# One unit of edges moved from the gathered to the sorted path of a graph layer: GATHERED 8 to 7, SORTED 17 to 18

## The chip, the cores and the metric

The kernel runs on one core of one Trainium2 chip. The metric is the device time of one execution in microseconds (us). The core has five engines that work side by side: TensorE (PE in the profile; its weight loads are PEld), VectorE (DVE), ScalarE (ACT), GpSimd (POOL) and SyncE (SP), which here only issues transfers.

## The reference

A graph layer with 12,500 nodes and 400,000 edges. `dst` is sorted; `src` is not.

```python
h = jnp.maximum(_layernorm(x, axis=-1), 0.0)        # (12500, 16)
h = h @ W_node.T
rf = edge_attr_64 @ W_review.T                      # (400000, 64) @ (64, 16)
m = (h[src] + rf) * edge_weight1
out = x + jax.ops.segment_sum(m, dst, num_segments=12500)
```

The sum over edges is linear, so the kernel first sums the raw 64 + 16 features of each edge, weighted, by destination node (into `acc`), and applies the two small weight matrices once at the end.

## The kernel before

**Units, lists, groups.** The 400,000 edges are 25 units of 16,000 edges: 125 tiles of 128 edges each. Five tiles (J = 5) make a group, so a unit is 25 groups. Every edge needs the row `h[src]` (16 values), and the kernel has two ways to bring it:

- *Gathered units* (`GATHERED = 8`, 200 groups in all, "P groups"). GpSimd issues one indirect DMA for each tile (line 574), so five for a group, into the slot of `vals_p` that the group uses; SyncE loads the 64 edge features beside it (line 441). There are `RP = 6` slots. GpSimd waits for the sum of group q - RP before it fills the slot again, and so does SyncE.
- *Sorted units* (`SORTED = 17`, 425 groups, "S groups"). VectorE sorts the 128 `src` of each tile of these units once at the start (a network of 28 stages, lines 762 and 763, over all sorted units at once). Then a unit is looked up with matmuls: for each of 128 ranks a one-hot matrix `hot` times a window of the table of `h`. That is 16 steps (`STEPS`) of 8 ranks, 64 matmuls a step (line 1162), 1024 a unit.

**The rounds.** The lookup of one unit is a round. A first round (before the loop) looks up sorted unit 0. A loop of `SORTED - 1` iterations looks up unit t + 1 and, in the same 16 steps, sums the 25 S groups of unit t, whose rows were looked up a round earlier (`SUMS` gives the one or two S groups of each of the steps 1 to 15). A tail after the loop sums the S groups of the last unit. P groups are sprinkled over the steps: at the steps in `FIRST_STEPS` in the first round, at those in `P_STEPS` in each loop round, one group a step. At the end of a round 16 transposes (line 1170, `turn_ranks`) turn the rows found, ScalarE (line 666) and VectorE (line 940, `split_ranks`) round them to two halves, and the next round begins.

**What a step holds on each engine, in program order.** TensorE: `look_up(step)` (64 matmuls, line 1162), `unsort` of the next step's S groups (line 1176), then `sum_p` if the step has a P group (20 matmul records, line 1186), then `sum_s` for its S groups (20 each, line 1196). `look_up(x)` waits for `chosen` of step x - 2, which VectorE gives.

VectorE, one step behind, for x = step - 1:

```python
copy_upper(u, x)     # line 874, waits for look_up(x)
make_hot(u, step)    # line 818, two instructions
copy_pair(u, x)      # line 880
add_of_p(x)          # line 924, only if x is in P_STEPS
copy_one(u, x)       # line 885
make_perm(t, step + 2)   # line 913
keep_valid(u, x)     # line 889, gives chosen
add_of_s(x, 0)       # line 932
# hits_p of step + 2: line 893, only if step + 2 is in P_STEPS
add_of_s(x, 1)
hits_s(t, step + 2)  # line 893
```

Each `add_p` and `add_s` first loads its destination window from `base_row` into a register. ScalarE weighs the hits (line 636: five instructions for each group, P or S), makes `rel_p` (line 640) and `rel_s` (646), and places the sorted rows (660).

**What sets the order.** The order is written out by hand in each engine's program; semaphores tie the engines together. There is no planner. The outermost loop (`Fori(0, end)`) is a repeat for inputs that a single pass can't cover; with these inputs it runs once.

Of the kernel before, what the change touches and what calls it, by code (L numbers as in the profile page):

```python
# [23 lines left out]

LISTS = 125
CHUNK = 25 * P
GATHERED = 8
SORTED = 17
GROUPS = LISTS // J


# [48 lines left out]
    return f if f < CUT else f - CUT + SECOND  # L80


RP = 6

P_STEPS = [2, 3, 4, 6, 7, 8, 9, 10, 12, 13, 14, 15]
FIRST_STEPS = [8, 9, 10, 11, 12, 13, 14, 15]
PER_STEPS = len(P_STEPS)
PER_FIRST = len(FIRST_STEPS)  # L90
SUMS = [[]] + [list(range(25 * (x - 1) // 15, 25 * x // 15)) for x in range(1, STEPS)]
PER_PHASE = PER_STEPS + GROUPS
assert PER_STEPS % RP == 0


def slot_of(q):
    return (q - PER_FIRST) % RP


def first_in(slot):  # L100
    return [q for q in range(RP) if slot_of(q) == slot][0]


def step_of(g):
    return [y for y in range(STEPS) if g in SUMS[y]][0]
# [13 lines left out]
def place_p(x):  # L119
    return P_STEPS.index(x) + sum(len(SUMS[y]) for y in range(x))  # L120


def place_s(g, last):
    return (0 if last else sum(y <= step_of(g) for y in P_STEPS)) + g


def bass_gnn_preln(
# [17 lines left out]
    NG = TILES // J  # L145
    NQ = GATHERED * GROUPS
    NSG = SORTED * GROUPS
    QT = GATHERED * LISTS
    NPAD = CHUNKS * P
    assert E == C * CHUNK and TILES == (GATHERED + SORTED) * LISTS and N == C * NP  # L150
    assert N <= NPAD <= N + WINDOW and NQ == (SORTED - 1) * PER_STEPS + PER_FIRST

    h_ext = nc.dram_tensor("h_ext", (2 * NPAD, H), F32, kind="Internal").ap()
    low_dram = nc.dram_tensor("low_dram", (1, SORTED * P * LISTS + 4), F16, kind="Internal").ap()
    base_dram = nc.dram_tensor("base_dram", (2, NG), F32, kind="Internal").ap()
# [19 lines left out]
    with ExitStack() as ctx:  # L175
        def sb(name, shape, dt=F32):
            return ctx.enter_context(nc.sbuf_tensor(name, shape, dt))
# [9 lines left out]
        idx_t = sb("idx_t", [P, QT], I32)  # L187
        pos_t = sb("pos_t", [P, SORTED, LISTS, 2], F16)
        digit0 = sb("digit0", [C, SORTED, P], U8)
        digit_now = sb("digit_now", [C, SORTED, P], U8)  # L190
# [22 lines left out]

        key_a = src_f[:, GATHERED * P:].rearrange("p (u j) -> p u j", j=P)
        by_rank_raw = sb("by_rank", [P, max(LISTS * H, SORTED * P)])
# [16 lines left out]

        vals_p = sb("vals_p", [P, RP, J, F])
        sel_p = sb("sel_p", [P, RP, J, WINDOW])
        hit_p = sb("hit_p", [P, RP, J, WINDOW], F16)

# [124 lines left out]
        PARTS = 4  # L361
        idx_parts = [(k, min(PARTS, GATHERED - k)) for k in range(0, GATHERED, PARTS)]
        tile_parts = [(k, min(PARTS, 25 - k)) for k in range(0, 25, PARTS)]
# [43 lines left out]
        def _(sp):  # L407
# [3 lines left out]
            src_place = src_i.rearrange("p (u e) -> p u e", e=P)  # L411
            sp.dma_start(src_place[:, GATHERED:, :], src_tiles[:, GATHERED:, :]).then_inc(src_in, 16)
            sp.dma_start(src_place[:, 0:GATHERED, :], src_tiles[:, 0:GATHERED, :]).then_inc(rest_in, 16)
# [31 lines left out]
            with sp.Fori(0, end) as ps:  # L445
# [12 lines left out]
                def low_ahead(u, x, next_u):  # L458

                    b = x // 2  # L460
                    sp.wait_ge(hot_in, ps * (SORTED * BLOCKS) + u * BLOCKS + b + 1)
                    sp.sem_inc(begun_sp, 1)
                    if b + 2 < BLOCKS:
                        load_low(u, b + 2, b % 2)
                    else:
                        load_low(next_u, b + 2 - BLOCKS, b % 2)

                def sums_p(q, slot):

                    sp.wait_ge(summed_p, ps * NQ + q + 1)  # L470
                    sp.sem_inc(begun_sp, 1)
                    load_p(q + RP, slot)
# [9 lines left out]
                for step in range(STEPS):  # L482
                    if step % 2 == 0:
                        low_ahead(0, step, 1)
                    if step in FIRST_STEPS:
                        q = FIRST_STEPS.index(step)
                        sums_p(q, slot_of(q))
                with sp.Fori(0, SORTED - 1) as t:
                    u_next = sp.snap((t + 2) % SORTED)
                    for step in range(STEPS):  # L490
                        if step % 2 == 0:
                            low_ahead(t + 1, step, u_next)
                        if step in P_STEPS:
                            q = PER_FIRST + P_STEPS.index(step)
                            sums_p(t * PER_STEPS + q, slot_of(q))
# [87 lines left out]
        def _(act):  # L583
# [49 lines left out]
            with act.Fori(0, end) as ps:  # L633
# [5 lines left out]
                def rel_of_p(q, slot):  # L639
                    nc.scalar.copy(rel_p[:, slot], rel_t[:, bass.ds(q * J, J)].unsqueeze(2).to_broadcast([P, J, 2])).then_inc(rel_p_in, 1)  # L640

                def rel_of_s(u, x):
                    n = len(SUMS[x])
                    if n:
                        rows = rel_t[:, bass.ds(u * LISTS + (QT + SUMS[x][0] * J), n * J)].rearrange("p (s j) -> p s j", j=J)
                        nc.scalar.copy(rel_s[:, slots_of(x)], rows.unsqueeze(3).to_broadcast([P, n, J, 2])).then_inc(rel_s_in, 1)
# [22 lines left out]
                for step in range(STEPS):  # L669
                    if step + 3 in FIRST_STEPS:  # L670
                        q = FIRST_STEPS.index(step + 3)
                        rel_of_p(q, slot_of(q))
                    if step + 3 >= STEPS:
                        rel_of_s(0, step + 3 - STEPS)
                    if step + 2 in FIRST_STEPS:
                        q = FIRST_STEPS.index(step + 2)
                        sel_of_p(q, slot_of(q))
                round_ranks(0)
                with act.Fori(0, SORTED - 1) as t:
                    for step in range(STEPS):  # L680
                        if step > 1:
                            place_h(t, step)
                        for x in ([2, 3] if step == 0 else [step + 3]):
                            if x in P_STEPS:
                                q = PER_FIRST + P_STEPS.index(x)
# [595 lines left out]
```

## Time and profile before

| | |
|---|---|
| median of 3 runs | 1648.47 us (1647.38 to 1648.49) |
| the profiled execution, its own time | 1648.47 us |
| its span, first to last instruction | 1646.7 us |
| busy: PE, PEld, DVE | 1328.9, 1281.1, 1348.2 us |
| busy: ACT, POOL | 920.1, 1054.8 us |
| gathers (line 574) | 1000, mean 1035 ns |
| mean granted clock of TensorE | 0.916 of full speed |

"Busy" is time in which an engine executes; register, branch and semaphore instructions are not in it. TensorE's matmuls are pipelined, so the records of neighbours overlap and the start of one to the start of the next is the true pace. A line of the profile is that of the kernel before. The releaser that a row names for an idle time is inferred from semaphores; "issue" means that nothing the profile shows was waited for.

### The profile page before, as it was taken

How to read it: one execution, taken by the hardware profiler on the slowest of the kernel's cores; microseconds unless marked ns; L12 is line 12 of the kernel's file. 1: busy time of each engine (PE TensorE's matmuls, PEld its weight loads, DVE VectorE, ACT ScalarE, POOL GpSimd, SP SyncE). 2: the span in 40 equal slices, each digit the busy share in tenths (PEclk: the TensorE clock that was granted, in tenths of full speed). 3: DMA queues.
4: the chain of work that ended last, by engine and by line, in shares of the span. 5: the costliest groups of instructions: out<-in, count | busy, mean ns of one | idle time of the engine just before them, and what ended most of it. 6: DMA issues, size and time to landing. Idle time of an engine off the chain costs nothing.

```text
span 1646.7 us, 90549 instructions
## 1 busy us (share of the span) xinstructions
PE 1328.9 (81%) x32456; PEld 1281.1 (78%) x32456; DVE 1348.2 (82%) x3199; ACT 920.1 (56%) x3935; POOL 1054.8 (64%) x1071
## 2 busy tenths in 40 slices
PE   0106999888989897979797979798989898898954
PEld 0106998888979797979797979797979888897943
DVE  7998888887878787878787878787878888887865
ACT  1112375666656565656565656565757565665653
POOL 3282577777777676767676767767676767676300
PEclk9657999998999999999898989998999999898966
DMA  3504446464646464646464646455555646464553
GB/s 117 102 5 98 112 114 149 110 148 113 144 109 152 106 147 119 140 112 140 111 141 120 146 115 141 113 135 133 127 140 121 146 103 149 115 143 106 150 87 57
DMA packets 510615, 199.07 MB, mean 121 GB/s; under 512 B 472703, under 2 KB 491828, under 8 KB 509868
## 3 DMA queue, kind: packets, MB, share of 16 engines
q1 hardware_dynamic: 475381, 182.82, 44.1%
q0 software_dynamic: 32000, 8.26, 5.8%
q8 instruction: 286, 4.69, 1.3%
q10 hardware_dynamic: 2737, 1.58, 0.5%
q14 instruction: 211, 1.73, 0.4%
HBM read 189.59 MB, written 2.95 MB: 117 GB/s over the span
## 4 chain that ended last, share of the span: by engine, by line
PE 40%; DVE 23%; issue 17%; DVEq 10%; ACT 8%; DMA 1%; ACTq 1%; SPq 0%
PE found L1162 26%; PE seg L1196 7%; DVEq L928 6%; ACT mid L636 4%; PE seg L1186 4%; DVE big L818 3%; DVE found L880 2%; DVE found L874 2%; DVE perm L913 2%; DVEq L920 2%; ACT sel_p L636 2%; DVE acc L932 1%; PE edge_h L1176 1%; DVE big L762 1%; DMA big<-in_src_dram 1%
## 5 line engine op out<-in xcount | busy, mean ns | idle before, releaser
L574 POOL DMA_INDIRECT vals_p<-h_ext,idx_t x1000 | 1034.7, 1035 | 429.1 <-issue 283.6
L1162 PE MATMUL found<-table,big 128*128 128x128 f16 (+5 forms) x17408 | 883.5, 214 | 71.9 <-DVE by_rank L940 29.4
L1162 PEld LDWEIGHTS found<-table,big 128*128 128x128 f16 x17408 | 841.5, 101 | 93.7 <-DVE by_rank L940 32.7
L636 ACT ACTIVATE mid<-mid,wgt_t 128x48 f32<-128x48 f16 x2125 | 504.5, 320 | 139.8 <-DVE mid L893 137.5
L636 ACT ACTIVATE sel_p<-hit_p,wgt_t 128x48 f32<-128x48 f16 x1000 | 246.8, 322 | 276.0 <-DVE hit_p L893 256.7
L818 DVE TENSOR_SCALAR big<-low_all,own 128x2004 f16<-128x2004 f16 x548 | 391.4, 756 | 3.2 <-ACT rel_t L594 3.2
L1196 PE MATMUL seg<-mid 128*49 128x48 f32 (+1 forms) x8500 | 250.3, 213 | 63.0 <-ACT mid L660 45.2
L1196 PEld LDWEIGHTS seg<-mid 128*49 128x49 f32 (+1 forms) x8500 | 226.2, 128 | 71.3 <-ACT mid L636 47.4
L932 DVE SCALAR_TENSOR_TENSOR acc<-seg,count_s,acc 113x48 f32 x425 | 114.0, 268 | 186.9 <-PE seg L1196 85.3
L913 DVE TENSOR_TENSOR perm<-edge_no,pos_t 128x1280 f16<-128x1280 f16 (+1 forms) x255 | 180.4, 707 | 0.0
L874 DVE COPY_PREDICATED found<-bits,found 125x512 f32<-125x512 uint8 (+3 forms) x255 | 144.3, 566 | 7.4 <-PE found L1162 7.3
L1186 PE MATMUL seg<-sel_p,vals_p 128*47 128x48 f32 (+1 forms) x4000 | 128.0, 210 | 0.0
L893 DVE TENSOR_TENSOR mid<-edge_no,rel_s 128x480 f16<-128x480 f16 (+1 forms) x255 | 92.2, 362 | 41.0 <-issue 41.0
L880 DVE COPY_PREDICATED found<-bits,found 125x256 f32<-125x256 uint8 x272 | 113.9, 419 | 2.5
L666 ACT CAST by_rank<-found 128x500 f16<-128x500 f32 x68 | 36.3, 583 | 134.2 <-PE found L1170 126.1
L1186 PEld LDWEIGHTS seg<-sel_p,vals_p 128*47 128x47 f32 (+1 forms) x4000 | 103.1, 117 | 7.0
L1176 PE MATMUL edge_h<-by_rank,perm 128*128 128x32 f16 x2125 | 93.6, 178 | 4.3 <-DVE perm L913 2.2
L660 ACT COPY mid<-edge_h 128x320 f32<-128x320 f32 (+1 forms) x255 | 91.9, 360 | 2.3 <-PE edge_h L1176 2.2
L885 DVE COPY_PREDICATED found<-bits,found 125x128 f32<-125x128 uint8 x272 | 80.5, 296 | 13.0 <-DVE found L880 1.2
L1176 PEld LDWEIGHTS edge_h<-by_rank,perm 128*128 128x128 f16 x2125 | 78.6, 97 | 6.1 <-DVE perm L913 2.6
L889 DVE TENSOR_TENSOR big<-found,valid 125x128 f32<-125x128 f32 x272 | 77.8, 286 | 1.9
L1170 PE MATMUL found<-ident,big 125*128 125x125 f32 x272 | 43.4, 326 | 42.2 <-DVE big L889 42.2
(136 smaller groups left out, 548.9 us busy)
## 6 DMA issues: line engine op xcount, KB each, us to landing
low_all<-low_dram SPq DMA_DIRECT2D x136, 501.0 KB
mid<-in_edge_attr_dram SPq DMA_DIRECT2D x425, 160.0 KB
vals_p<-in_edge_attr_dram SPq DMA_DIRECT2D x206, 160.0 KB
vals_p<-h_ext,idx_t POOLq DMA_INDIRECT x1000
big<-in_dst_dram SPq DMA_DIRECT2D x1, 1562.5 KB
big<-in_edge_weight_dram SPq DMA_DIRECT2D x1, 1562.5 KB
h_ext<-mid SPq DMA_DIRECT2D x2, 781.2 KB
big<-in_src_dram SPq DMA_DIRECT2D x1, 1062.5 KB
```

Of the source, the lines that this page charges most:

```text
L574: pool.indirect_dma_start(vals_p[:, slot_of(q), j, R:F], None, h_ext, bass.IndirectOffsetOnAxis(ap=idx_t[:, q * J + j:q * J + j + 1], axis=0),
L636: last = nc.scalar.activation(sel[:, j, :], hit[:, j, :], ACT.Copy, scale=wgt_t[:, bass.ds(tile + j, 1)])
L818: return nc.vector.tensor_scalar(hot[:, k, a, :], low_all[:, k, :], own[:, a:a + 1], None, ALU.is_equal)
L874: nc.vector.copy_predicated(rows_of(x, 0, WIDTH[x] - HALF), bit_of(x, 2, WIDTH[x] - HALF), rows_of(x, HALF, WIDTH[x])).then_inc(upper_in, 1)
L880: nc.vector.copy_predicated(rows_of(x, 0, 2), bit_of(x, 1, 2), rows_of(x, 2, 4)).then_inc(pair_in, 1)
L913: nc.vector.tensor_tensor(perm[:, slots_of(x)].rearrange("p s q (e i) -> p (s q) e i", i=2), edge_no[:].rearrange("p (e i) -> p e i", i=2) ...
L928: base = dve.value_load(base_row[0:1, bass.ds(u * GROUPS + (NQ + g), 1)], min_val=0, max_val=N)
L932: nc.vector.scalar_tensor_tensor(out=window, in0=seg_s(g), scalar=count_s[0:row_of(FS), 0:1], in1=window, op0=ALU.mult, op1=ALU.add).then_ ...
L1162: last = nc.tensor.matmul(found[x % 2][:, r * P:r * P + n], hot[:, x // 2 % 2, a, col:col + P], rows, start=(a == 0 and part == 0), stop=( ...
L1176: last = nc.tensor.matmul(edge_of(g)[:, q * 2 * H:(q + 1) * 2 * H], perm[:, g % RS, q, :], by_rank[:, g * J + q].rearrange("p i f -> p (i ...
L1186: last = nc.tensor.matmul(seg_p(x)[row_of(low):row_of(high - 1) + 1, :], vals_p[:, slot, j, low:high], sel_p[:, slot, j, :], start=(j == 0 ...
L1196: last = nc.tensor.matmul(seg_s(g)[row_of(low):row_of(high - 1) + 1, :], vals_s[:, g % RS, j, low:high], sel_s[:, g % RS, j, :], start=(j ...
```

## The change

One unit (125 tiles, 25 groups, 16,000 edges) goes from the gathered to the sorted path. The loop over rounds has 17 iterations where it had 16. 175 P groups are left, 10 in each loop round and 5 in the first (12 and 8 before), in 5 slots instead of 6.

```diff
-GATHERED = 8
-SORTED = 17
+GATHERED = 7
+SORTED = 18
 GROUPS = LISTS // J
...
-RP = 6
+RP = 5
...
-P_STEPS = [2, 3, 4, 6, 7, 8, 9, 10, 12, 13, 14, 15]
-FIRST_STEPS = [8, 9, 10, 11, 12, 13, 14, 15]
+P_STEPS = [2, 4, 5, 7, 8, 10, 11, 13, 14, 15]
+FIRST_STEPS = [11, 12, 13, 14, 15]
 PER_STEPS = len(P_STEPS)
 PER_FIRST = len(FIRST_STEPS)
```

All else follows from these constants: the arrays over sorted units (`key_a`, `key_b`, `node`, `temp`, 17 x 128 = 2176 elements a partition) grow to 18 x 128 = 2304, `idx_t` shrinks by 125 columns, and the semaphore counts change with them. The order of the code is not touched.

## Rows read from the trace of the kernel before

**Rows 1.** Part 1 of the page: busy time of each engine over the span.

```profile
PE 1328.9 (81%) x32456; PEld 1281.1 (78%) x32456; DVE 1348.2 (82%) x3199; ACT 920.1 (56%) x3935; POOL 1054.8 (64%) x1071
```

**Rows 2.** Busy time by stretch: stretch, its length, PE, PEld, DVE, ACT, POOL, clock, DMA.

```profile
714.00:800.00 86.00, 75.96 (x1909) 73.73 (x1908) 70.33 (x181) 52.77 (x232) 61.23 (x61) 0.96 0.55 129
...
146.80:203.10 56.30, 54.45 (x1184) 53.04 (x1184) 46.95 (x114) 10.60 (x48) 20.10 (x20) 0.97 0.35 97
```

**Rows 3.** Timeline of PE, the transposes that end a round: start, duration, instructions.

```profile
203.14 2.07 PE L1170 MATMUL found<-ident,big 125*128 125x125 f32 x16 [1.53 <-DVE big L889]
...
285.21 2.07 PE L1170 MATMUL found<-ident,big 125*128 125x125 f32 x16 [1.22 <-DVE big L889]
...
1571.26 3.16 PE L1170 MATMUL found<-ident,big 125*128 125x125 f32 x16 [2.62 <-DVE big L889]
```

**Rows 4.** Waits of DVE, the first over the whole run, two in 714 to 800.

```profile
DVE found L874 <- PE found L1162: 7.3, 11, 1.3
...
DVE acc L932 <- PE seg L1196: 5.4, 8, 1.0
...
DVE mid L893 <- issue: 3.0, 1, 3.0
```

**Rows 5.** Timeline of DVE, 764 to 786: marks of five neighbouring steps.

```profile
764.69 0.42 DVE L880 COPY_PREDICATED found<-bits,found 125x256 f32<-125x256 uint8 x1
...
766.19 0.28 DVE L889 TENSOR_TENSOR big<-found,valid 125x128 f32<-125x128 f32 x1
...
769.93 0.42 DVE L880 COPY_PREDICATED found<-bits,found 125x256 f32<-125x256 uint8 x1
...
773.42 0.69 DVE L874 COPY_PREDICATED found<-bits,found 125x512 f32<-125x512 uint8 x1
...
775.33 0.42 DVE L880 COPY_PREDICATED found<-bits,found 125x256 f32<-125x256 uint8 x1
...
779.75 0.41 DVE L880 COPY_PREDICATED found<-bits,found 125x256 f32<-125x256 uint8 x1
...
785.07 0.42 DVE L880 COPY_PREDICATED found<-bits,found 125x256 f32<-125x256 uint8 x1
```

**Rows 6.** Timeline of PE around the same steps.

```profile
766.19 0.64 PE L1186 MATMUL seg<-sel_p,vals_p 128*47 128x48 f32 x20
766.64 1.08 PE L1196 MATMUL seg<-mid 128*49 128x48 f32 x40
767.66 3.75 PE L1162 MATMUL found<-table,big 128*128 128x128 f16 x64
```

**Rows 7.** Groups of POOL by line, 285.2 to 1485.6: count, busy, mean, idle before.

```profile
L574 POOL DMA_INDIRECT vals_p<-h_ext,idx_t x850 | 867.4, 1020 | 333.0 <-issue 240.1 <-PE seg L1186 92.9
```

**Rows 8.** Timeline of PE in the first round.

```profile
184.25 0.64 PE L1186 MATMUL seg<-sel_p,vals_p 128*47 128x48 f32 x20
184.82 3.59 PE L1162 MATMUL found<-table,big 128*128 128x128 f16 x64
```

**Rows 9.** Groups of DVE by line and form: three of the stages before the first round.

```profile
L763 DVE TENSOR_TENSOR big<-by_rank 125x1088 f32<-125x1088 f32 x14 | 18.0, 1285 | 0.0
...
L743 DVE SCALAR_TENSOR_TENSOR big<-big,iota 125x2176 f32<-125x2176 f32 x1 | 2.4, 2427 | 0.0
...
L785 DVE TENSOR_SCALAR big<-big 125x2176 f32<-125x2176 f32 x1 | 1.3, 1295 | 0.0
```

**Rows 10.** Timeline of ACT at the start.

```profile
20.18 2.00 ACT L585 CAST big<-big 125x2176 f32<-125x2176 int32 x1 [18.08 <-DMA big<-in_src_dram]
```

**Rows 11.** Groups of DVE in 1544 to 1571 (no gathers left), then 628 to 713.3.

```profile
L818 DVE TENSOR_SCALAR big<-low_all,own 128x2004 f16<-128x2004 f16 x10 | 6.9, 736 | 0.0
...
L818 DVE TENSOR_SCALAR big<-low_all,own 128x2004 f16<-128x2004 f16 x32 | 23.0, 761 | 0.0
```

**Rows 12.** Groups of DVE by form, whole run: a P group's two instructions.

```profile
L893 DVE TENSOR_TENSOR hit_p<-edge_no,rel_p 128x240 f16<-128x240 f16 x200 | 56.3, 281 | 4.6 <-issue 4.6
...
L924 DVE SCALAR_TENSOR_TENSOR acc<-seg,count_p,acc 97x48 f32 x200 | 52.2, 261 | 13.4 <-issue 13.2
```

## The prediction

> **What bounds the kernel now.** I began with the shares of busy time [rows 1]. They decide nothing: DVE 82%, PE 81%, POOL 64%. So I took one loop round apart with the busy time by stretch [rows 2]: in 86 us PE works 76.0, DVE 70.3, ACT 52.8, POOL 61.2. PE looks like the bound. The next three views say otherwise.
>
> First, the period. The transposes that end a round start at 203.14, 285.21 and, after 15 more rounds, at 1571.26 [rows 3]. The first loop round is 82.07 us, the other fifteen (1571.26 - 285.21) / 15 = 85.74 each. The three parts around them are 146.8 us before the first round, 56.3 for the first round and 75.4 from the last transposes to the end of the span at 1646.7 [rows 3].
>
> Second, who waits inside a round. In the whole run DVE waited for a lookup 11 times, 7.3 us in all [rows 4], and I find all of those before the loop; in the loop not once. The line-932 waits in one round look like waits for PE's sums (5.4 us, 8 times). But the sums of a step end microseconds before DVE comes to add them; these idle times of about 0.67 us are what the register load before each add costs. Third, the timeline confirms it: PE's lookup of step 10 runs from 767.66 to 771.41 [rows 6], and DVE takes it up at 773.42 [rows 5], 2.0 us late. DVE's `keep_valid` of step 8 ends at 766.47 [rows 5], and the lookup of step 10 that needs it starts at 767.66 [rows 6], 1.2 us later. So neither waits for the other there, and of the two it is DVE that has the queue in front of it. At the round's end PE does stand still for DVE's last `keep_valid` (2.6 us in the last row of [rows 3]) and then DVE for its next iteration (3.0 us [rows 4]). Hence: **DVE's own instruction stream, gaps of register loads included, sets the round**, PE is close behind (about 1 us of slack), and POOL is far: 850 gathers took 867.4 + 240.1 us of issue gaps, 1.303 us each, and POOL idled another 92.9 us for slots [rows 7].
>
> **The change, part by part.**
>
> *One more loop round.* The loop has 17 iterations for 16, so one more period of 85.74 us. It brings 1024 lookup matmuls, 25 S groups and their loads; all of them are inside the measured period. +85.7.
>
> The period contains the 3.0 us at DVE's loop head [rows 4]; entering the loop, DVE does not pay it, and the first loop round is 3.67 us shorter [rows 3]. The Trainium skill (Runtime: NRT & Kernel Launch, section Instruction fetch mechanics) says that a taken branch outside the two resident blocks of code breaks the sequential prefetch and must fetch its target first. That speaks against the change, which buys one branch back more; the trace agrees, with the 3.67 us. If a branch back cost nothing the added round would be 82.07 and the sum 3.7 lower; the period as measured already pays it, and I keep it.
>
> *Two P groups fewer in each loop round.* Steps 3, 6, 9 and 12 lose one, 5 and 11 gain one. On the engine that paces, a P group has two instructions, `hits_p` (281 ns) and `add_p` (261 ns) [rows 12]. What they cost on the path I read from neighbouring steps with the same widths. From `copy_pair` of step 8 to that of step 9 (no `hits_p` between, since step 11 has no P group): 769.93 - 764.69 = 5.24. From step 9 to 10 (with one): 775.33 - 769.93 = 5.40 [rows 5]. So `hits_p` costs 0.16. From step 11 to 12 (no `add_p`, with `hits_p`): 785.07 - 779.75 = 5.32, but its `copy_upper` is a quarter narrower, 0.14 less; like for like 5.46, no less than the 5.40 with one. So `add_p` costs nothing: it lies in the time in which `copy_one` would wait for `copy_pair` to finish; if that cover were gone it would cost its 0.26. Saving a round: 2 x 0.16 = 0.32, and over 17 rounds -5.4. Bounds: 0 (the gap of a register load reappears where the instruction was) and 2 x (0.281 + 0.261) = 1.08 (all of both), -18.4 over 17 rounds.
>
> On PE a P group costs 766.64 - 766.19 = 0.45 [rows 6], so 0.9 a round. It widens a slack that already exists, so I count nothing. ACT works 52.8 of 86 us for 12 + 25 groups [rows 2], 1.4 a group with all it does; two fewer are under 3 us on an engine that has 33 to spare. On POOL ten gathers are 13.0 us of a round; it already waits for slots. Hidden, all three.
>
> *Relief of DVE by fewer gathers.* `make_hot` takes 736 ns with no gathers running, 761 with them [rows 11]. Giving back a sixth of that: 25 ns x 32 / 6 = 0.13 a round, 2.3 in all; two windows of different steps, so I leave it at nothing and keep it in the range.
>
> *Five slots instead of six.* With ten P groups in a round a slot is used every five groups. The shortest way from a sum to the next use of its slot is 7 steps (4 to 11, for one), about 35 us, and a group's gathers need 5 x 1.303 = 6.5. GpSimd's worst queue is the three groups freed at steps 13, 14, 15, each within about 5 us: 20 us of gathers against more than 40 until step 7. SyncE's loads wait in the same order and have the same time. Nothing.
>
> *The first round.* It loses the P groups of steps 8, 9 and 10. Here PE does pace (DVE waits for lookups, the 7.3 us of [rows 4]), and a P group costs 184.82 - 184.25 = 0.57 [rows 8]. -1.7. Bounds: 0 and 3 x 0.64.
>
> *Before the first round.* DVE runs from one pass to the next without idle time (the 0.0 in [rows 9]), on arrays that grow from 17 to 18 units. The 56 instructions of the sorting network have 1088 elements, 1285 ns; a pass of 2176 is 2427 [rows 9], so 1.05 ns an element and 64 elements more are 0.067: +3.8. Five passes of the 2427 kind: 128 elements, 0.134 each, +0.7. Nine of the 1295 kind [rows 9]: 0.07 each, +0.6. ScalarE's conversion of 2.00 us ahead of them: +0.1. The `src` load lands at 20.18 after a wait of 18.08 [rows 10], behind `x`; by their shapes the two are 1844 KB, and 62 KB more are +0.6. Sum +5.8; bounds 4.5 (load hidden, small passes covered) and 7.5.
>
> *The tail.* It sums one unit as before; five passes over the sorted units' digits lie in DVE's stream, four of about 2.4 us and one of 1.35: 4 x 0.134 + 0.07 = +0.6 (bounds 0 and 1).
>
> *The sum.* 85.7 - 5.4 - 1.7 + 5.8 + 0.6 = +85.0. The span goes from 1646.7 to 1731.7; outside it lie 1.8 us (the execution took 1648.47, which is also the median of the runs), so **1733.5 us**, 5.2% slower.
>
> **Rivals.**
>
> *PE paces after all* (15%). For it: 76.0 of 86 busy against 70.3, and only about 1 us of slack. Against it: DVE's backlog of 2 us at each step. Then a round falls by 0.9 instead of 0.32, 17 x 0.58 = 9.9 more: 1723.6.
>
> *Gaps move and are not saved* (18%). A gap of a register load is 5.4 / 8 = 0.67 us [rows 4], and whether it shows depends on what DVE still has queued when the load begins. If the new order of `hits_p` and `add_p` eats the saving, a round stays at 85.74; if it opens one gap more, a round loses 0.67 against my sum: 1738.9 to 1744.9.
>
> *Gathers pace* (3%), which is the one that ends on the other side. If the round followed POOL it would fall as 50 to 60, from 85.74 to 71.5, until PE's 76.0 - 0.9 = 75.1 stops it. Then the loop is 17 x 75.1 = 1276.7 for 82.07 + 15 x 85.74 = 1368.1, and the time 1648.5 - 91.4 + 4.7 = 1561.8. The point from which it decides: the loop must lose what the parts around it gain (4.7), which needs a round of (1363.4 + 3.7) / 17 = 80.4, 5.3 less than now, 2.7 for each P group removed. Only POOL's 6.5 us a group is above that; DVE, PE and ACT have 0.54, 0.45 and 1.4. Against it: POOL waited 92.9 us for slots that PE frees [rows 7], and PE shows no wait for a gather.
>
> *Slots come late* (3%). If one P group in a round waited 2 us for its slot or its load: +34, 1767. Against it the 35 us above.
>
> A rest of 1% for anything else. My forecast has 60%, its own range 1728 to 1739.
>
> **How the numbers follow.** The range takes in the PE rival and the bounds of the P groups' price: 1733.5 + 5.4 - 18.4 = 1720.5 below, 1744.9 above; with the bounds of the term before the first round (-1.3 and +1.7, of which I take most) 1719 to 1746. That leaves out the two 3% cases, the rest and the ends of the others, under 2 in 10. Slower by over 0.2% (about what a measurement of this kernel can tell from no change): all cases but the gathers' and half of the rest, 96%; faster 3%; same 1%.
>
> **What would show it.** Line 1170's transposes 18 times; the period about 85.4 after a first one of about 81.8; `copy_pair` to `copy_pair` of 5.24 where it was 5.40, at steps 6 and 9 with steps around them unchanged; DVE still without waits for line 1162 in the loop; the first round near 54.6; the first lookup at about 152.6 instead of 146.8; PE's idle time a round up by about 0.6; POOL's waits for slots longer, and its gathers at 1.3 us each as now. The prediction is wrong if the period is under 84.5 (PE paced, or the gathers' relief is real) or over 86 (new gaps), and wholly wrong if it is near 75.

## The result, and the profile after

| | before | after |
|---|---|---|
| median of 3 runs | 1648.47 us | 1734.90 us (1732.55 to 1735.05) |
| ratio, with its 95% interval | | 1.0531 [1.0502, 1.0559] |
| profiled execution, its own time | 1648.47 | 1738.82 |
| its span | 1646.7 | 1737.1 |

Forecast: 1733.5, range 1719 to 1746. The kernel is slower by 5.3%, and the time lies in the range. The profiled execution of after lies 3.9 us above the median of its runs, that of before on its median; so the parts below, which are read from the two traces, add up to more (+90.4) than the medians differ (+86.4). Two more kernels that are the kernel after with only idle instructions added (below) each ran beside the kernel before on one chip, and there the distance was 90.2 and 89.8. TensorE's mean granted clock was 0.916 in the profile before and 0.913 after, so the clock is not what changed.

The shares of busy time of after; they answer to [rows 1]:

```profile
PE 1402.1 (81%) x33622; PEld 1351.2 (78%) x33622; DVE 1407.9 (81%) x3305; ACT 927.1 (53%) x3944; POOL 904.8 (52%) x946
```

PE and DVE each gained one round's work (+73 and +60 us) and lost the P groups' few us; POOL lost 125 of 1000 gathers and 150 us. The time followed the first two and not the last; the parts of the span say more.

PE's timeline, the marks that cut the span into parts. First the first lookup of the kernel before, which [rows 3] does not show, then the four marks of after:

```profile
146.84 8.53 PE L1162 MATMUL found<-table,big 128*128 128x32 f16 x192 [2.18 <-ACT rel_t L594]
```

```profile
154.04 8.52 PE L1162 MATMUL found<-table,big 128*128 128x32 f16 x192 [2.22 <-ACT rel_t L594]
...
208.29 2.07 PE L1170 MATMUL found<-ident,big 125*128 125x125 f32 x16 [1.53 <-DVE big L889]
...
290.37 2.65 PE L1170 MATMUL found<-ident,big 125*128 125x125 f32 x16 [2.72 <-DVE big L889]
...
1660.19 3.57 PE L1170 MATMUL found<-ident,big 125*128 125x125 f32 x16 [2.62 <-DVE big L889]
```

From these rows, [rows 3] and the spans:

| part | before | after | difference | forecast |
|---|---|---|---|---|
| to the first lookup | 146.84 | 154.04 | +7.2 | +5.8 |
| first round | 56.30 | 54.25 | -2.05 | -1.7 |
| first loop round | 82.07 | 82.08 | 0.0 | -0.3 |
| later loop rounds | 15 x 85.74 | 16 x 85.61 | +83.8 | +80.6 |
| after the last transposes | 75.4 | 76.9 | +1.5 | +0.6 |

Two things stand out: the added round cost what a round costs, and with two P groups fewer a later round was shorter by 0.13 us, where 0.32 was forecast. The period 85.61 is (1660.19 - 290.37) / 16.

Busy time by stretch of after (same columns as [rows 2]: PE, PEld, DVE, ACT, POOL, clock, DMA); the first round, the later loop rounds together, the tail:

```profile
152.00:208.30 56.30, 52.42 (x1125) 51.49 (x1125) 48.30 (x115) 8.30 (x35) 10.53 (x10) 0.97 0.31 90
...
290.40:1660.20 1369.80, 1214.14 (x29841) 1177.00 (x29841) 1109.49 (x2816) 806.93 (x3504) 781.99 (x781) 0.95 0.52 124
...
1660.20:1737.10 76.90, 40.78 (x699) 31.80 (x699) 46.17 (x98) 36.99 (x157) 0.00 (x0) 0.59 0.43 66
```

Divided by 16, a later round holds PE 75.9, DVE 69.3, ACT 50.4, POOL 48.9. POOL went from 61 to 49 and ACT lost 2, and the round did not follow.

The waits of DVE (290 to 1574, 15 rounds; its three longest) and then those of POOL (whole run) in after: total, times, longest; then POOL's gathers by line over 290.4 to 1574.4. They answer to [rows 4] and [rows 7]:

```profile
DVE acc L932 <- PE seg L1196: 73.5, 115, 1.1
DVE acc L932 <- issue: 58.7, 118, 0.7
DVE mid L893 <- issue: 39.9, 15, 3.3
```

```profile
POOL vals_p L574 <- PE seg L1186: 428.2, 113, 73.3
```

```profile
L574 POOL DMA_INDIRECT vals_p<-h_ext,idx_t x751 | 751.8, 1001 | 532.9 <-PE seg L1186 333.0 <-issue 199.8
```

No row of DVE's view names line 874: DVE never waits for a lookup there, as before. POOL's waits for a free slot are 333 us in 15 rounds, where they were 92.9 in 14, and a gather takes (751.8 + 199.8) / 751 = 1.27 us.

### The profile page after: what moved, and what is told of

Its sections match the earlier page's. It is cut to its first block, busy times and chain, and to the rows that moved or that the text cites. A ratio compares the mean times of both kernels' runs of the same rounds, so it can differ in the third digit from the quotient of the medians.

```text
span 1737.1 us, 93012 instructions
## 1 busy us (share of the span) xinstructions
PE 1402.1 (81%) x33622; PEld 1351.2 (78%) x33622; DVE 1407.9 (81%) x3305; ACT 927.1 (53%) x3944; POOL 904.8 (52%) x946
## 3 DMA queue, kind: packets, MB, share of 16 engines
q14 instruction: 205, 1.68, 0.3%
## 4 chain that ended last, share of the span: by engine, by line
PE 50%; DVE 23%; issue 13%; DVEq 9%; ACT 3%; DMA 1%; ACTq 0%; SPq 0%
PE found L1162 35%; PE seg L1196 8%; DVEq L928 5%; DVE big L818 4%; PE seg L1186 3%; DVE found L880 2%; DVE found L874 2%; PE edge_h L1176 2%; DVE perm L913 2%; PE found L1170 1%; DVE by_rank L762 1%; DMA big<-in_src_dram 1%; DVE found L885 1%; ACT mid L636 1%; DVE big L763 1%
## 5 line engine op out<-in xcount | busy, mean ns | idle before, releaser
L574 POOL DMA_INDIRECT vals_p<-h_ext,idx_t x875 | 885.5, 1012 | 664.5 <-PE seg L1186 428.2
L1162 PE MATMUL found<-table,big 128*128 128x128 f16 (+6 forms) x18432 | 935.3, 214 | 77.3 <-DVE by_rank L940 37.5
L1162 PEld LDWEIGHTS found<-table,big 128*128 128x128 f16 x18432 | 893.3, 101 | 98.8 <-DVE by_rank L940 42.1
L636 ACT ACTIVATE mid<-mid,wgt_t 128x48 f32<-128x48 f16 x2250 | 534.4, 320 | 191.2 <-DVE mid L893 189.6
L818 DVE TENSOR_SCALAR big<-low_all,own 128x2004 f16<-128x2004 f16 x580 | 411.4, 751 | 3.7 <-DMA low_all<-low_dram 3.7
L636 ACT ACTIVATE sel_p<-hit_p,wgt_t 128x48 f32<-128x48 f16 x875 | 216.9, 322 | 290.1 <-DVE hit_p L893 262.4
L1196 PE MATMUL seg<-mid 128*47 128x48 f32 (+1 forms) x9000 | 270.1, 213 | 60.5 <-ACT mid L660 43.9
L1196 PEld LDWEIGHTS seg<-mid 128*47 128x47 f32 (+1 forms) x9000 | 241.4, 128 | 72.6 <-ACT mid L636 37.9
L874 DVE COPY_PREDICATED found<-bits,found 125x512 f32<-125x512 uint8 (+1 forms) x270 | 152.5, 565 | 5.5 <-PE found L1162 5.4
L1186 PE MATMUL seg<-sel_p,vals_p 128*47 128x48 f32 (+1 forms) x3500 | 113.3, 210 | 0.8 <-issue 0.8
```

Source lines behind the costliest of these rows:

```text
L574: pool.indirect_dma_start(vals_p[:, slot_of(q), j, R:F], None, h_ext, bass.IndirectOffsetOnAxis(ap=idx_t[:, q * J + j:q * J + j + 1], axis=0),
L636: last = nc.scalar.activation(sel[:, j, :], hit[:, j, :], ACT.Copy, scale=wgt_t[:, bass.ds(tile + j, 1)])
L818: return nc.vector.tensor_scalar(hot[:, k, a, :], low_all[:, k, :], own[:, a:a + 1], None, ALU.is_equal)
L874: nc.vector.copy_predicated(rows_of(x, 0, WIDTH[x] - HALF), bit_of(x, 2, WIDTH[x] - HALF), rows_of(x, HALF, WIDTH[x])).then_inc(upper_in, 1)
L1162: last = nc.tensor.matmul(found[x % 2][:, r * P:r * P + n], hot[:, x // 2 % 2, a, col:col + P], rows, start=(a == 0 and part == 0), stop=( ...
L1186: last = nc.tensor.matmul(seg_p(x)[row_of(low):row_of(high - 1) + 1, :], vals_p[:, slot, j, low:high], sel_p[:, slot, j, :], start=(j == 0 ...
```

## The experiments

"Period" is the mean of the loop rounds after the first, from transposes to transposes; it was 85.74 before and 85.61 after. It comes from one profiled execution; executions of one kernel differ by some us, which is 0.1 to 0.2 a round, so a period alone does not settle differences of that size. Ratios are to the kernel before on the same chip. The edits of the first five are to the kernel before.

### One gather of five: do the gathers pace?

```diff
-                    for j in range(J):
+                    for j in range(1):
                         # one indirect gather (line 574)
```

Four of five gathers of every P group are left out, and the rows of the other tiles are zero.

> The kernel before, but GpSimd gathers only the first tile of each P group (200 gathers instead of 1000); the node rows of the other four tiles are left out (set to zero once), so the sums lack them. DVE paces the rounds: the time stays, less at most the relief of make_hot (25 ns x 32 x 4/5 = 0.6 us a round, 10 in all): 1638 to 1649. Gathers pace: rounds fall by far, to PE's 75 or so: under 1500. PE paces: no change, 1648.

1641.8 us, ratio 0.9971 [0.9960, 0.9981], period 85.29. Removing 48 gathers of a round gives back 0.45 us. So POOL does not pace. The expectation put what is left on a relief of `make_hot` on DVE, and the row by line over 628 to 713, which answers to the last row of [rows 11], seems to say so:

```profile
L819 DVE TENSOR_SCALAR big<-low_all,own 128x2004 f16<-128x2004 f16 x32 | 22.5, 744 | 0.0
```

744 ns for 761, 32 times, is 0.54 a round. But the same row of the kernel with `hits_p` twice (below), which issues all 60 gathers of a round, has the same duration:

```profile
L819 DVE TENSOR_SCALAR big<-low_all,own 128x2004 f16<-128x2004 f16 x32 | 22.5, 743 | 0.0
```

So the duration of `make_hot` changes with the order of the instructions around it at least as much as with the gathers, and what gives the 0.45 back is not shown. If it is proportional to the gathers, the ten that the change removes are a fifth of it: about 0.1.

### The P sums with one tile: does PE pace?

```diff
-                    for j in range(J):
+                    for j in range(1):
...
-                                start=(j == 0), stop=(j == J - 1))
+                                start=True, stop=True)
```

Four fifths of the matmuls of `sum_p` are left out.

> The kernel before, but sum_p multiplies only the first of the five tiles of each P group (4 of 20 matmul records); the other four tiles' sums are left out. PE loses 0.36 us for each P group. DVE paces: only the first round, where PE paces, gets shorter (8 x 0.4 = 3): about 1645. PE paces the loop: 12 x 0.36 x 16 = 69 more: about 1577.

1644.7 us, 0.9990 [0.9979, 1.0001], period 85.53. Twelve P groups of a round lose four fifths of their 0.45 us on PE [rows 6], 4.3 us, and the period falls by 0.2. PE's timeline, from which the 85.53 is (1566.69 - 283.74) / 15:

```profile
283.74 2.07 PE L1170 MATMUL found<-ident,big 125*128 125x125 f32 x16 [1.75 <-DVE big L889]
...
1566.69 2.57 PE L1170 MATMUL found<-ident,big 125*128 125x125 f32 x16 [2.81 <-DVE big L889]
```

PE does not pace the loop. The first round went from 56.30 to 54.98 (201.50 - 146.52), 1.3 less where 3 was expected: PE paces it only in part.

### `hits_p` twice: does DVE pace, and what is a `hits_p` worth?

```diff
                     find_hits(hit_p[:, slot], rel_p[:, slot], J)
+                    find_hits(hit_q[:, slot], rel_p[:, slot], J)
```

> The kernel before, with each hits_p issued a second time into a spare tile: one DVE instruction of 0.28 us more for each P group, nothing else. DVE paces: 192 in the loop x 0.16 to 0.20 = 31 to 38 more: 1679 to 1687, the period up from 85.7 by about 2.1. PE paces with 1 us of slack a step: it is hidden, 1648 to 1653. If gaps at fixed places of the code move as well, up to 0.7 us a round (11 in all) in either direction on top.

1676.4 us, 1.0183 [1.0166, 1.0200]. PE's timeline, the transposes that end the first loop round and the last:

```profile
286.20 2.95 PE L1172 MATMUL found<-ident,big 125*128 125x125 f32 x16 [2.72 <-DVE big L890]
...
1597.48 3.42 PE L1172 MATMUL found<-ident,big 125*128 125x125 f32 x16 [2.60 <-DVE big L890]
```

(1597.48 - 286.20) / 15 = 87.42, 1.68 more than before for 12 instructions: 0.14 each, close to the 0.16 that the prediction read from two neighbouring steps. The whole kernel took 29.8 us more than the kernel before on its chip (1646.65), just under the 31 to 38 that was expected; the 0.14 is a net figure, since `make_hot` was shorter in this run (743 ns against 761, above). An instruction put into DVE's stream lengthens the round; 4.3 us of work taken out of PE hardly does the reverse. DVE's stream paces.

### The new placement alone

The 17 sorted units stay; the step lists and `RP = 5` are those of after, and 35 of the 200 P groups are left out; the counts that other instructions wait for are adapted.

```diff
-RP = 6
+RP = 5
...
-P_STEPS = [2, 3, 4, 6, 7, 8, 9, 10, 12, 13, 14, 15]
-FIRST_STEPS = [8, 9, 10, 11, 12, 13, 14, 15]
+P_STEPS = [2, 4, 5, 7, 8, 10, 11, 13, 14, 15]
+FIRST_STEPS = [11, 12, 13, 14, 15]
...
-    NQ = GATHERED * GROUPS
+    NQ = (SORTED - 1) * PER_STEPS + PER_FIRST
```

> The P groups' new order alone: 5 slots, the new step lists (10 and 5 groups), but still 17 sorted units and 16 loop rounds; the last 35 P groups are left out. DVE paces, at my price of hits_p: 16 x 0.32 + 1.7 = 6.8 less: about 1641.7. At what the changed kernel's period gave (85.61 for 85.74): 16 x 0.13 + 2 = about 4 less, 1644.5. PE paces: 16 x 0.9 + 1.7 = 16 less: 1632. Gathers pace: 35 x 6.5 = 228 less, until PE stops it: under 1500.

1643.53 us, 0.9983 [0.9973, 0.9992]: 3.1 us less. Its PE timeline:

```profile
201.10 3.29 PE L1171 MATMUL found<-ident,big 125*128 125x125 f32 x16 [1.53 <-DVE big L890]
283.68 3.50 PE L1171 MATMUL found<-ident,big 125*128 125x125 f32 x16 [2.73 <-DVE big L890]
...
1568.45 2.07 PE L1171 MATMUL found<-ident,big 125*128 125x125 f32 x16 [2.61 <-DVE big L890]
```

The period is (1568.45 - 283.68) / 15 = 85.65, so 0.09 saved a round, and the first round is 2.0 us shorter. The timed runs say the same with an interval: 1.3 to 4.4 us less, of which the first round has 2.0, so at most 2.4 us or 0.15 a round is left for the 16 loop rounds. The prediction's prices would have given 6.8 less, which lies outside. This splits the change: 35 P groups fewer and their new places give 3.1 us, and the other 90 or so (86.4 + 3.1) are one round more and the longer preparation. A P group left out is worth about 0.1 us here, and 25 of them are replaced by a whole round of 1024 lookup matmuls.

### Four slots instead of six

```diff
-RP = 6
+RP = 4
```

> The kernel before with RP = 4 slots instead of 6, all P groups as before. The shortest way from a sum to the next use of its slot falls to four groups, 4 steps (6 to 10), about 20 us, for 6.5 us of gathers. DVE paces and slots don't matter: 1648 within 0.3%. Slots matter: GpSimd's lead is gone (it needs 12 x 6.5 = 78 of the 85.7 us), the first loop rounds wait for gathers: 2 us a round or more, over 1680.

1648.87 us, 1.0016 [1.0007, 1.0026]. The first round took 59.0 us and the first loop round 83.93 (56.3 and 82.07 before), and in these two PE waits for gathers four times, 8.3 us in all; after them never. The period was 85.67, no longer than before. So four slots cost something once, at the start, and nothing later. In after, with five, PE never waits for a gather: five slots are no term of the change.

### The change in the other direction: GATHERED 9

```diff
-GATHERED = 8
-SORTED = 17
+GATHERED = 9
+SORTED = 16
...
-RP = 6
+RP = 7
...
+P_STEPS = [2, 3, 4, 5, 6, 7, 8, 9, 10, 11, 12, 13, 14, 15]
+FIRST_STEPS = [1, 2, 3, 4, 5, 6, 7, 8, 9, 10, 11, 12, 13, 14, 15]
```

The first P groups' `rel_p`, `sel_p` and `hits_p` are moved ahead of the first round.

> The step in the other direction: GATHERED 9, SORTED 16, RP 7, 14 P groups in each of 15 loop rounds (steps 2 to 15) and 15 in the first (steps 1 to 15, so the first two are prepared ahead of it). A round fewer. DVE paces everywhere: 1648.5 - 85.7 + 15 x 0.32 - 5.8 + 7 x 0.57 = about 1566. But 225 groups x 6.5 = 1466 us of gathers that begin at 80 end at 1546, and the tail of 76 comes after them: GpSimd then paces, about 1625 to 1632. If gathers paced before already, it is 25 x 6.5 = 163 slower than before: 1811.

Missed: 1663.34 us, 1.0114 [1.0092, 1.0135], although a whole round is gone. PE's timeline; POOL by line over 299 to 1584; a wait of PE over the whole run:

```profile
204.20 3.60 PE L1174 MATMUL found<-ident,big 125*128 125x125 f32 x16
...
1584.12 2.07 PE L1174 MATMUL found<-ident,big 125*128 125x125 f32 x16 [1.06 <-DVE big L892]
```

```profile
L574 POOL DMA_INDIRECT vals_p<-h_ext,idx_t x976 | 983.2, 1007 | 297.5 <-issue 292.9 <-PE seg L1190 4.6
```

```profile
PE seg L1190 <- DMA vals_p<-h_ext,idx_t: 106.3, 56, 4.1
```

POOL waits 4.6 us for slots in 1285 us: it never stops. One gather costs (983.2 + 292.9) / 976 = 1.31 us, 70 of them a round 91.5, and the mean of all 15 loop rounds is (1584.12 - 204.20) / 15 = 92.0. Now the gathers pace, and PE waits for them. With 60 gathers a round POOL needs 78 of 85.7 us, with 50 it needs 64. So the kernel before stood on the last step at which the gathers are covered: a unit more of them costs 1.1%, a unit less 5.3%. The expectation that the gathers would pace held, but its 1625 to 1632 lies over 30 us too low: it priced a gather at 1.30 us, while over the whole run the 1125 gathers took 1.33 each, and POOL's waits for slots add 11 us.

### Idle instructions ahead of DVE's code, 128 and 40

Where did the missing 0.19 us of the P groups' price go? The distances between `copy_pair` of neighbouring steps (line 880), in us; both kernels repeat theirs closely in most rounds but for the steps with two values:

| step to step | 1-2 | 2-3 | 5-6 | 6-7 | 8-9 | 9-10 | 12-13 |
|---|---|---|---|---|---|---|---|
| before | 4.54 | 4.92 | 5.83 | 5.40 | 5.24 | 5.40 | 5.64 |
| after | 4.33 | 5.51 or 6.10 | 5.39 | 5.61 or 5.78 | 5.39 | 5.24 | 5.33 |

At 8-9, where only a `hits_p` came, and at 9-10, where a `hits_p` and an `add_p` went, the forecast holds: +0.15 and -0.16. But other steps lengthened by up to 1.2 us and others shortened by 0.3 to 0.4. DVE's timeline of after, steps 2 to 3 and 6 to 7:

```profile
566.17 0.42 DVE L880 COPY_PREDICATED found<-bits,found 125x256 f32<-125x256 uint8 x1
...
567.16 0.27 DVE L924 SCALAR_TENSOR_TENSOR acc<-seg,count_p,acc 97x48 f32 x1 [0.57 <-issue]
...
570.14 0.27 DVE L932 SCALAR_TENSOR_TENSOR acc<-seg,count_s,acc 113x48 f32 x1 [1.03 <-PE seg L1196]
...
572.27 0.42 DVE L880 COPY_PREDICATED found<-bits,found 125x256 f32<-125x256 uint8 x1
...
589.42 0.27 DVE L932 SCALAR_TENSOR_TENSOR acc<-seg,count_s,acc 113x48 f32 x1 [0.47 <-issue]
590.38 0.27 DVE L932 SCALAR_TENSOR_TENSOR acc<-seg,count_s,acc 113x48 f32 x1 [0.68 <-DVE acc L932]
```

The usual gap ahead of a second add is 0.67; here one is 1.03, and there are gaps of 0.57 and 0.47 where the same instruction elsewhere has none. The 1.03 comes in every round of after, the other two in most. The kernel before has such gaps too, at other steps, in each of its rounds: one of 1.02 at step 5 and one ahead of a `hits_p` at step 12, which the changed kernel has not (there 5-6 and 12-13 are shorter):

```profile
752.43 0.27 DVE L932 SCALAR_TENSOR_TENSOR acc<-seg,count_s,acc 113x48 f32 x1 [1.02 <-PE seg L1196]
...
787.48 0.28 DVE L893 TENSOR_TENSOR hit_p<-edge_no,rel_p 128x240 f16<-128x240 f16 x1 [0.28 <-issue]
```

If they belong to places in the code and not to the work, then idle instructions ahead of DVE's first work must move them. Both kernels are the kernel after with this edit, `n` being 128 or 40:

```diff
+            for _ in range(n):
+                dve.sem_inc(begun_dve, 1)
```

> The changed kernel with 128 semaphore increments ahead of DVE's first work, where it waits for x: nothing but the place of all later code of DVE is shifted. If the gaps of the loop (0.57 at add_p and 1.03 at the second add of step 2, 0.47 at the first add of step 6) are tied to the place of the code, they go elsewhere: to other steps, the period anywhere from 84.9 to 86.3. If they belong to the order of the instructions and their waits, they stay at these steps and the period at 85.6.

128: 1735.65 us, 1.0550 [1.0526, 1.0573], period 85.46, the extra gaps at the same steps as in after.

> The changed kernel with 40 semaphore increments ahead of DVE's first work, instead of the 128 that moved nothing (a shift by a power of two could be blind to a period of the code's blocks). Gaps tied to the place of the code: the 1.03 of step 2 and the 0.47 of step 6 go to other steps, the step from the third to the fourth copy_pair falls from 5.5 or 6.1 to 5.1. Gaps tied to the order of the instructions: they stay, period 85.5 to 85.6, time 1733 to 1737.

40: 1735.97 us, 1.0543 [1.0527, 1.0559], period 85.61. DVE's timeline (its line numbers are two higher), an add of step 1, the second add of step 2, and four `copy_pair`:

```profile
566.25 0.27 DVE L934 SCALAR_TENSOR_TENSOR acc<-seg,count_s,acc 113x48 f32 x1 [1.03 <-issue]
...
571.84 0.27 DVE L934 SCALAR_TENSOR_TENSOR acc<-seg,count_s,acc 113x48 f32 x1 [0.67 <-PE seg L1198]
...
594.44 0.41 DVE L882 COPY_PREDICATED found<-bits,found 125x256 f32<-125x256 uint8 x1
...
598.91 0.42 DVE L882 COPY_PREDICATED found<-bits,found 125x256 f32<-125x256 uint8 x1
...
604.57 0.41 DVE L882 COPY_PREDICATED found<-bits,found 125x256 f32<-125x256 uint8 x1
...
609.80 0.42 DVE L882 COPY_PREDICATED found<-bits,found 125x256 f32<-125x256 uint8 x1
```

The gap of step 2 is back to 0.67, and step 1 has one of 1.03 instead. Step 8 to 9 is now 5.66 (5.39 in after), 12 to 13 is 5.68 (5.33), 1 to 2 is 4.68 (4.33), 6 to 7 is 5.24 to 5.37 (5.61 or 5.78), and 2 to 3 is 5.1 to 5.5 by round, where 5.1 was expected. The gaps moved, with no work changed, and their sum nearly stayed: the three periods of the same work are 85.61, 85.46 and 85.61, and the three medians lie within 1.1 us. Shown: the extra gaps hang on the place of the code. That 128 instructions leave them where they are would fit a pattern that repeats at 128 or at a divisor of it, but no other shift was tried. Why a place costs time is not shown. The Trainium skill (Runtime: NRT & Kernel Launch, section Instruction fetch mechanics) says that instructions are fetched in blocks ahead of use and that crossing into the next block is mostly hidden; if these gaps are such crossings, 0.3 to 0.6 us of each shows on DVE here, but no run separates that from other reasons.

### The register load moved ahead

If gaps of register loads are part of what paces, then taking them away must shorten the round on both kernels. The address of a step's second S group is loaded behind `make_hot`, where DVE has its two instructions of some 0.75 us each queued [rows 11], and not between the two adds:

```diff
+                    def second_base(x):
+                        if len(SUMS[x]) > 1:
+                            bases[SUMS[x][1]] = base_of(t, SUMS[x][1])
...
-                            add_s(t, SUMS[x][n], added_t + place_s(SUMS[x][n], False))
+                            g = SUMS[x][n]
+                            add_s(t, g, added_t + place_s(g, False), bases.pop(g, None))
...
                         make_hot(u, step)
                         if step:
+                            second_base(step - 1)
                             copy_pair(u, step - 1)
```

> The kernel before, with the register load for the second S add of a step moved up, behind make_hot, where DVE has 1.4 us of work queued (nine steps of a loop round; the work is the same). DVE's stream paces: the 0.67 us idle in front of nine adds goes, up to 6.0 a round; PE has about 1 us of slack a step and 3.4 us of idle inside a round, so it takes over after 3 to 5: period 81 to 82.5, time 1580 to 1605. PE paces already: no change, 1646. Gathers need 12 x 6.5 = 78 a round and would not pace yet; if they do pace, no change either.

On the kernel before: **1594.78 us, 0.9684 [0.9671, 0.9697]**, which beats both kernels. PE's timeline, then DVE's at one step, then DVE's waits over 285 to 1500:

```profile
282.58 2.07 PE L1182 MATMUL found<-ident,big 125*128 125x125 f32 x16 [1.79 <-DVE big L889]
...
1519.58 2.07 PE L1182 MATMUL found<-ident,big 125*128 125x125 f32 x16 [1.55 <-DVE big L889]
```

```profile
553.11 0.28 DVE L889 TENSOR_TENSOR big<-found,valid 125x128 f32<-125x128 f32 x1
553.44 0.68 DVE L936 SCALAR_TENSOR_TENSOR acc<-seg,count_s,acc 113x48 f32 x2
554.04 0.40 DVE L893 TENSOR_TENSOR mid<-edge_no,rel_s 128x480 f16<-128x480 f16 x1
```

```profile
DVE acc L936 <- issue: 64.7, 147, 0.7
DVE found L874 <- PE found L1174: 18.7, 60, 0.5
```

The two adds stand together (0.68 us for both), with no 0.67 between them. The period is (1519.58 - 282.58) / 15 = 82.47, 3.27 less. And a wait appears that the loop did not have: DVE waits for lookups 60 times, 0.3 us each. So PE's slack in the kernel before was at least 3 us a round, and DVE's gaps were what hid it. The nine gaps that the edit takes away were 6.0 us; the rest of them went into these waits (18.7 us, 1.3 a round) and into gaps elsewhere.

> The changed kernel with the same early register load. DVE's stream paces: period 80.5 to 82.5, time 1735 - 16 x 3 to 5 = 1650 to 1685, and still slower than the same edit on the kernel before by one round and the longer start, 85 to 90. If PE paces now in both, the two P groups fewer are worth 0.9 a round instead of about 0.1, and the distance shrinks to about 75.

On the kernel after: 1675.74 us, 1.0181 [1.0167, 1.0195], period 81.82. Against the other early-load kernel the change costs 81.0 us, not 90. That is between the two cases of the expectation: 85 to 90 if DVE paces, 75 if PE does. Two P groups fewer are worth 82.47 - 81.82 = 0.65 a round by the two profiled executions, which lie 75.5 us apart; scaled to the medians, 81.0 apart, it is about 0.3 (an estimate that spreads the 5.5 us over 17 rounds). Either is more than the 0.13 of the kernels without the early load, but how much of it is PE's work and how much are gaps that moved was not separated.

## Why the prediction was right, and where it was off

The sign, the size and the cause held; two terms of the sum were mis-sized, and a third can't be resolved.

**One more round at the full period: right.** The first loop round is 82.08 and the later ones 85.61, so a round that is entered by the branch back is 3.5 us longer (3.67 before), and it is such a round that was added. DVE's idle time at the loop head is 2.7 of it (39.9 / 15, above). The rule that was cited from the Trainium skill (Runtime: NRT & Kernel Launch, section Instruction fetch mechanics) spoke of such a price of a branch taken out of the resident code; the trace of after agrees with a price, with the 3.5, but no run shows which code is resident.

**DVE's stream with its gaps paces: right.** Twelve instructions more on it cost 1.68 a round, 4.3 us less on PE gave 0.2, 48 gathers fewer 0.45. That PE paces (the 15% rival) falls with the second, that gathers pace falls with the third, and that slots come late falls with the four slots. But PE's slack was put at about 1 us from one step; the early register load shows over 3 in a round. And the relief of DVE by fewer gathers, 25 ns of each `make_hot`, which the prediction kept in its range, is not borne out as such: 743 ns came with all gathers running.

**Two P groups fewer: mis-sized.** Forecast 0.32 a round, measured 0.13 (0.28 with the shift by 128, 0.13 with that by 40, 0.09 and by its timed runs at most 0.15 with the placement alone), so 17 rounds gave back about 2 us (0.13 each) and not 5.4. A single period says little; together they lie below the forecast, and the timed runs of the placement alone are the firmest of them. The price of a `hits_p`, 0.16, was right at the step where it was read and 0.14 when doubled. What failed was to apply it to the sum of all steps while the gaps stay: the change of six places shifted the code, and gaps closed at some steps and opened at others. The prediction named 5.24 for 5.40 at steps 6 and 9, with the steps around unchanged, as its sign; step 9 gave it, step 6 went to 5.61 or 5.78 instead. This is the rival "gaps move and are not saved" in part, and in the loop its 85.74 lies about as near to the measured 85.61 as the forecast 85.42 does on the other side. The shift by 40 instructions shows the moving; that new gaps ate the rest of the saving is read from the table of steps and was not tried by itself.

**Before the first round: mis-sized.** Forecast +5.8, measured +7.2. ScalarE's conversion shows where; it answers to [rows 10]:

```profile
22.19 2.11 ACT L585 CAST big<-big 125x2304 f32<-125x2304 int32 x1 [20.09 <-DMA big<-in_src_dram]
```

The conversion, which waits for the `src` load, starts 2.0 us later, not 0.6: the load's bytes were priced at the mean rate of both loads. That is the missing 1.4. It is no accident of one execution: with 17 sorted units the conversion starts at 19.7 to 20.2 us in each profile, with 18 at 22.1 to 22.5; the one with 16 has 19.1, so the steps are not even. Whether it is the size or the order of the transfers was not tried. DVE's terms held: one pass of each kind answers to [rows 9],

```profile
29.82 1.35 DVE L762 TENSOR_TENSOR by_rank<-big 125x1152 f32<-125x1152 f32 x1
24.67 2.56 DVE L743 SCALAR_TENSOR_TENSOR big<-big,iota 125x2304 f32<-125x2304 f32 x1
```

2.56 for 2.427 is the forecast 0.13, and 1.35 for 1.285 the 0.067.

**The first round: right in size.** -2.05 for -1.7; the placement alone gave -2.0. That PE paces there holds only in part: eight P sums without four fifths of their matmuls gave 1.3, where 3 was expected.

**The tail: open.** +1.5 for +0.6, but the tails of the two kernels closest by are 76.3 (placement alone, with 17 units) and 75.3 us (128 idle instructions, with 18), so the order isn't even that of the work and the term can't be resolved.

**The total.** The parts came out at +90.4 for +85.0. The errors of the terms do not cancel, they add up to the 5.4. That the median is within 1.4 us of the forecast is therefore partly luck: the profiled execution lay 3.9 above it, and the two kernels with idle instructions were 90.2 and 89.8 above the kernel before beside them.

## What to carry to other kernels

When work moves from one path to another, ask of each side what a unit of it costs on the engine that paces: here 25 groups of gathers were almost free (they lay on an engine with 8 us to spare) and the round that replaced them was all price. Check at the same time how near the free side is to its edge; one unit further, the gathers paced. And count the gaps between instructions as load of an engine: an engine that is busy 82% can set the pace, and moving its scalar loads behind long work was worth more than any division of units that was tried.

## What the runs showed of the hardware

- A register load between two DVE instructions leaves DVE idle for 0.67 us here; issued behind the two instructions of `make_hot` it leaves no gap at the adds (0.68 us for both), and nine of them moved so took 3.27 us off a round.
- DVE's extra gaps of 0.3 to 0.6 us sit at places of the code: 40 idle instructions move them, 128 leave them where they are, and the time is nearly the same (1735.97 and 1735.65, 1734.90 without).
- Behind a loop's branch back DVE stands idle for 2.7 us on the mean, and the round is 3.5 us longer than the one that is entered without it (3.67 in the kernel before).
- Gathers of 128 rows cost 1.27 to 1.31 us each on POOL in the loop, with 50, 60 and 70 of them a round.
